# Identity products among the modulation products, the second value fold moved there, and half 1's z products moved ahead of the scan

### What does this kernel compute?

```python
mod = (_silu(L0_c) @ L0_wmod).reshape(8, 6, 1, -1)      # "modulation products", for layer 0 and again for layer 1
h = _layernorm(x) * (1 + ca) + sa
v = einsum('bthl,ld->bhtd', (h @ Wv_down).reshape(b, t, H, L), Wv_up)  # the kernel folds Wv_down with Wv_up, in two halves
x = x + ga * attention(h)                                # 16 heads, exact softmax with row maxima
...
h = _layernorm(x) * (1 + ca) + sa                        # layer 1
xr, z = split(h @ W_in.T)                                # 512 inner columns each
xs = _silu(conv(xr));  dt = _softplus(...)
state = exp(dt * a) * state + dt * xs * b_sel            # the scan: 16 states, 512 channels
x = x + ga * ((y * _silu(z)) @ W_out.T)
h = _layernorm(x) * (1 + cb) + sb                        # "norm steps"
x = x + gb * butterfly_ffn(h)
```

### Which lines change?

Three edits. First, 11 products of the bf16 identity with four copies of itself (512 columns, result unused, into PSUM bank 4) stand between the modulation products, the second half of the value fold comes right behind them instead of in step 0 of the maxima, and 4 more identity products follow. Second, half 1's four z products stand between the front part and the scan on TensorE, in banks 2 and 3, and ScalarE copies each z tile behind an exp(dt a) of round 0, where both were threaded into the scan before. Third, the norm of half 0 begins 0.2 rounds sooner, its application and everything behind it stands 0.1 to 0.2 rounds later.

```diff
--- before.py
+++ after.py
@@ -120,10 +120,10 @@
     TO_SCALE = [qj for qj in ORDER if way(*qj) != "added"]
     MIXED = ((0, 3), (1, 3))
     TILE_ORDER = (0, 1, 3, 2, 4, 5, 6, 7)
-    AT_Z, Z_BANK, AT_BENT = (2.5, 5.5, 8.5, 11.5), 3, (29.0, 29.5, 30.0, 30.5)
+    AT_BENT = (29.0, 29.5, 30.0, 30.5)
     AT_YG = (17.5, 18.2, 18.9)
     AT_YT, AT_OUT = (17.8, 18.5, 19.3, 20.1), (18.9, 19.7, 20.5, 21.3)
-    AT_LN, AT_UP, UP_STEP = 22.4, 24.7, 0.8
+    AT_LN, AT_UP, UP_STEP = 22.2, 24.9, 0.8
 
     Z_BANKS, Z_PLACE, Z_STEP = (2, 3), 90, 4
     XR = R + 2 * S
@@ -997,7 +997,7 @@
 
             def keep_z(i):
                 wait(z_psum, i + 1)
-                z_kept.step(A(z_tiles[i], whole(Z_BANKS[i % 2] if i < TH else Z_BANK), ACT.Copy))
+                z_kept.step(A(z_tiles[i], whole(Z_BANKS[i % 2]), ACT.Copy))
 
             def gates_of_x():
                 for i in range(TH):
@@ -1047,9 +1047,6 @@
             def gates_of_scan():
 
                 for i in range(TH):
-                    yield AT_Z[i] + 0.9
-                    keep_z(TH + i)
-                for i in range(TH):
                     yield AT_BENT[i]
                     if i == 0:
                         wait(yg_ready, TH)
@@ -1061,11 +1058,11 @@
                     yield AT_YT[k] + 0.3
                     turned_gated(k)
                 for i in range(TH):
-                    yield AT_LN + 0.5 + 0.2 * i
+                    yield AT_LN + 0.8 + 0.2 * i
                     wait(ln_ready[3][0], 1)
                     (ln_even, ln_odd)[i % 2][3][0].step(A(normal[3][i], X[:, i], ACT.Identity,
                                                           bias=norm[:, 5, i:i + 1], scale=norm[:, 4, i:i + 1]))
-                yield AT_LN + 1.9
+                yield AT_LN + 2.2
                 norm_turned(3, 0)
                 for f in range(FT):
                     yield AT_UP + UP_STEP * f + 0.6
@@ -1083,6 +1080,8 @@
                     if s == 0:
                         wait(dt_ready[h], d + 1)
                     a_ready.step(A(whole(A_BANKS[n % 2]), dt_t[:, d, half_cols(h)], ACT.Exp, scale=a_neg[:, s:s + 1]))
+                    if q == 0:
+                        keep_z(TH + d)
                     if d == 0 and q >= 2:
                         scale_states(q - 2, 2)
                     if d >= 2 and q:
@@ -1558,6 +1557,12 @@
         @block.tensor
         def _(pe):
             mm, tr = nc.tensor.matmul, nc.tensor.transpose
+            def keep_busy(bank, times):
+
+                for _ in range(times):
+                    mm(PS[:, bank, :].rearrange("p (a n) -> p a n", a=4), identb[:, :],
+                       identb[:, :].unsqueeze(1).broadcast_to([P, 4, P]), start=True, stop=True)
+
             def modulation(out, l, kind, k):
 
                 for kk in range(CT):
@@ -1647,7 +1652,11 @@
                 for n in range(2):
                     for k in range(CT):
                         last = modulation(mod_cols[:, b, n, k:k + 1], l, kind + n, k)
+                        if (b, n, k) != (len(MOD_ROWS) - 1, 1, CT - 1):
+                            keep_busy(4, 1)
             last.then_inc(ev("mod_psum"), 1)
+            fold_of_values(1)
+            keep_busy(4, 4)
 
             def values(i):
 
@@ -1892,8 +1901,10 @@
 
             def gate_of_x(i):
 
-                if i >= 2:
+                if i % TH >= 2:
                     wait(z_kept, i - 1)
+                elif i >= TH:
+                    wait(d_read[1], i - TH + 3)
                 else:
                     wait(w_con_ready, FT // 2)
                 for k in range(CT):
@@ -1943,11 +1954,11 @@
                         times_v(g - LAG, part_of)
                     if maxima and MAX_PER_STEP * j + 2 + part_of < MAXES:
                         scores_for_max(hg * MAXES + MAX_PER_STEP * j + 2 + part_of)
-                if st == 0:
-                    fold_of_values(1)
             advance(parts, DONE - 1)
 
 
+            for i in range(TH, NT):
+                gate_of_x(i)
             wait(d_read[0], TH)
 
             def sum_states(q, j):
@@ -1958,12 +1969,10 @@
                 i, bank, m = h * TH + j, SUM_BANKS[h][j], TO_SCALE.index((q, j))
                 if s == 0:
                     if h == 0:
+                        wait(z_kept, NT)
                         wait(dt_ready[1], DTL)
-                        wait(d_read[1], TH)
                     elif j == 3:
                         wait(yg_ready, TILE_ORDER.index(3) + 1)
-                    else:
-                        wait(z_kept, NT)
                     if (h, j) not in MIXED:
                         wait(d_read[h], TH)
                         mm(whole(bank), ident[:, :], y_s[:, i], start=True, stop=False)
@@ -2054,21 +2063,6 @@
                               start=(f == 0), stop=(f == FT - 1))
                 res_psum.step(last)
 
-            def gates_of_scan():
-
-                for i in range(TH):
-                    yield AT_Z[i]
-                    if i == 0:
-                        wait(d_read[1], TH)
-                    wait(z_kept, TH + i)
-                    for k in range(CT):
-                        at = (TH + i) * P
-                        last = mm(whole(Z_BANK), hT[:, k, at:at + P], w_in1[:, k, DI:2 * DI],
-                                  start=(k == 0), stop=(k == CT - 1))
-                        if k == 0:
-                            yield AT_Z[i] + 0.5
-                    z_psum.step(last)
-
             def turns_of_scan():
 
                 for k in range(TH):
@@ -2081,14 +2075,14 @@
                     yield AT_OUT[k]
                     for _ in output(k):
                         yield AT_OUT[k] + 0.25
-                yield AT_LN + 1.4
+                yield AT_LN + 1.8
                 norm_half(3, 0)
                 for f in range(FT):
                     yield AT_UP + UP_STEP * f
                     for _ in up(0, f):
                         yield AT_UP + UP_STEP * f + 0.4
 
-            parts = due([gates_of_scan(), turns_of_scan(), steps_of_scan()])
+            parts = due([turns_of_scan(), steps_of_scan()])
             for q in range(ROUNDS):
                 wait(h_ready, (q + 1) * DTL)
                 for n, j in enumerate(TURNS):
```

### What does the profiler show before the change?

One profiled execution on the slowest core, in us unless ns is written; L12 is line 12 of the kernel. 1 busy time (PEld: TensorE's weight loads), 2 busy tenths in 40 slices (PEclk: granted clock), 3 DMA queues, 4 the chain that ended last, 5 costly groups with the idle time before them and its releaser, 6 DMA issues. The chain is left out here.

```text
span 586.9 us, 9766 instructions; the slowest of 8 cores (581.7 to 586.9 us)
## 1 busy us (share of the span) xinstructions
PE 511.6 (87%) x3814; PEld 328.9 (56%) x3814; DVE 401.1 (68%) x655; ACT 317.9 (54%) x465; POOL 299.7 (51%) x245
## 2 busy tenths in 40 slices
PE   2999898999999999998998598888888578788997
PEld 2955765555555776665443255454456344447846
DVE  3346577989899312447737879999998888894101
ACT  1313113443435768664557668889876677865230
POOL 1000150999999102012024388999997989931200
PEclk9999689999999999999999779999999999999999
DMA  8964574400000000000010212122211211000011
GB/s 212 255 220 128 178 214 167 150 4 2 3 2 2 4 2 2 2 2 0 3 37 0 56 37 54 49 43 55 54 36 37 37 36 37 19 0 1 0 37 36
DMA packets 22195, 32.47 MB, mean 55 GB/s; under 512 B 4515, under 2 KB 13219, under 8 KB 22147
## 3 DMA queue, kind: packets, MB, share of 16 engines
q1 hardware_dynamic: 20918, 30.73, 19.5%
q10 hardware_dynamic: 1232, 1.12, 0.6%
HBM read 24.25 MB, written 1.21 MB: 43 GB/s over the span
## 5 line engine op out<-in xcount | busy, mean ns | idle before, releaser
L833 POOL TENSOR_TENSOR arena<-arena 128x1024 f32<-128x1024 f32 x44 | 103.5, 2365 | 15.5 <-DVE arena L1430 14.5
L1019 ACT ACTIVATE arena<-PS 128x1024 f32<-128x1024 f32 x72 | 73.6, 1024 | 68.8 <-PE PS L1738 52.1
L2100 PEld LDWEIGHTS PS<-ident,arena 128*128 128x128 f32 x512 | 59.6, 144 | 82.7 <-issue 34.5
L2100 PE MATMUL PS<-ident,arena 128*128 128x128 f32 x512 | 75.0, 283 | 34.8 <-ACT z_first L1038 19.5
L1302 DVE TENSOR_REDUCE slots<-PS 128x1 f32<-128x512 f32 (+3 forms) x152 | 93.0, 659 | 17.4 <-PE PS L1728 15.5
L1085 ACT ACTIVATE PS<-arena,a_neg 128x512 f32<-128x512 f32 x128 | 87.7, 688 | 12.3 <-DVE arena L1530 10.9
L1530 DVE TENSOR_TENSOR_SCAN arena<-PS,carry,arena 128x512 f32<-128x512 f32 x64 | 79.0, 1270 | 11.6 <-ACT PS L1085 11.6
L1530 DVE TENSOR_TENSOR_SCAN arena<-PS,arena 128x512 f32<-128x512 f32 x64 | 74.0, 1208 | 4.3 <-ACT PS L1085 4.2
L1725 PE MATMUL PS<-arena 96*128 96x512 bf16 (+3 forms) x192 | 58.4, 341 | 6.0 <-DVE slots L1302 2.2
L1738 PE MATMUL PS<-arena 99*128 99x128 bf16 x576 | 55.4, 219 | 0.0
L833 POOL TENSOR_TENSOR arena<-arena,cos 128x1024 f32<-128x1024 f32 x20 | 47.4, 2368 | 10.8 <-DVE arena L1530 10.8
(11 more groups left out here) (245 smaller groups left out, 919.8 us busy)
## 6 DMA issues: line engine op xcount, KB each, us to landing
arena<-b_d SPq DMA_DIRECT2D x22, 256.0 KB, 3.7
arena<-arena SPq DMA_DIRECT2D x22, 192.0 KB
cos<-b_d SPq DMA_DIRECT2D x10, 256.0 KB, 3.7
arena<-arena SPq DMA_DIRECT2D x22, 64.0 KB
z_first<-in_x SPq DMA_DIRECT2D x2, 512.0 KB, 8.0
arena<-in_WqT SPq DMA_DIRECT2D x1, 1024.0 KB, 11.7
arena<-in_WkT SPq DMA_DIRECT2D x1, 1024.0 KB, 14.2
w_in<-in_WvT SPq DMA_DIRECT2D x1, 1024.0 KB, 17.2
```

The lines of the kernel that those rows point to most:

```text
L833: u_ready.step(pool.tensor_tensor(u_r[u % UPAIRS], dtx[:, 2 * p:2 * p + 2, half_cols(h)], bb[q % BRING].unsqueeze(1).broadcast_to([P, 2, H ...
L1019: ins = A(pT[g % P_RING], PS[:, 2 * (g % 2):2 * (g % 2) + 2, :].rearrange("p a n -> p (a n)"), ACT.Exp, scale=SCALE)
L2100: last = tr(PS[:, TURN_BANKS[j % 2], d * P:(d + 1) * P], h_r[q % HROUNDS][:, d, j * P:(j + 1) * P], ident[:, :])
```

### How fast was the old version?

| what | value |
|---|---|
| time, median of 3 runs | 591.44 us (590.86 to 593.82) |
| the profiled execution's own time | 588.93 us |
| its span, slowest core (core 1) | 586.9 us |
| spans of the 8 cores | 581.7 to 586.9 us |
| mean granted TensorE clock | 0.971 to 0.974 |
| busy: TensorE, VectorE, ScalarE, GpSimd | 87%, 68%, 54%, 51% of the span |
| one exp(dt a) of 128x512 on ScalarE (line 1085) | 688 ns, 128 of them |
| the scan, by the timeline of VectorE's first scan | from 329.91 us |

### Did it help?

The edit saved 0.59% of the run time.

| | before | after |
|---|---|---|
| median of the 20 executions of each in the comparison | 593.2 us | 589.89 us |
| after / before | | 0.9941 (95% interval 0.992 to 0.9961) |
| mean over executions of the cores' mean span | 585.9 to 586.3 us | 581.5 us |
| the same of the slowest core | 590.6 to 590.8 us | 587.6 us |
| the same of the fastest core | 582.2 to 582.8 us | 576.4 us |

On 591.44 us the ratio is 588.0 us: 3.5 us won, where 5.9 were forecast. (The two values of before in the span rows come from the two later series of runs.) In some executions of either kernel the cores of a die stand at a lower clock and the time is longer, as cores 0 and 1 do from 324 to 484 us in the profiled execution of the kernel after; this is no part of the change, so ratios and mean spans leave such executions out, and rows behind 324 us are read from cores 2 to 7, most of all from core 7.

What follows compares the result with a forecast made beforehand. TensorE at half clock was taken to set the pace at the start of attention until 78 us, and to slow the scan's start. 591.4 - 4.3 - 1.9 = 585.2, stated as 585.5 us, range 581.5 to 590.0.

Steps and rivals of the forecast that it cites:

- the step that was given nothing: Half 0's norm steps, moved in the scan: claimed to change the time by 0 us.
- 4.3 us at the front: Start of attention: step 1 begins 3.3 us sooner, and about 1 us more is won up to 78 us at full clock.
- 1.9 at the scan's start: Start of the scan: 3 us won by a full clock, less 1.1 us for the z copies, net 1.9 us.
- The sum: Front: at full clock, 11 identity products add 2.3 us, 4 more 0.8, the fold 1.8; step 0's scores take 1.3.
- The strongest rival: Front at half clock, step 1 2 us later; with z copies' 1.1 us, 594.5 us; chance of slower 0.08.
- 3.3 were forecast: Front: step 1 of attention begins at about 71.5 us instead of 74.81, 3.3 us won.
- the 2.3 of the sum: Front: 11 identity products, an estimated 0.21 us each at full clock, add 2.3 us to the modulation.
- not by 1.1 us: Start of the scan: four z copies on ScalarE between the first exponentials put the scans back by about 1.1 us.
- the 3 that were forecast: Start of the scan: at full clock the early turns halve and VectorE's exponential waits mostly go, 3 us won.

### Why was the prediction right in its direction and too large?

**The main cause of the win is the step that was given nothing.** The forecast was 585.5 us, 5.9 us below 591.4; measured was a ratio of 0.9941 (0.992 to 0.9961), 588.0 us, 3.5 won. With half 0's norm steps moved alone, the kernel took 0.9929 of the time before (0.9894 to 0.9963): 4.2 us, the whole win. The step that failed is "moving the norm steps I take as 0". Most of the price stood in the trace of before: in core 7 ScalarE waited 2.9 us for GpSimd's norm factors up to 463.9 us, and the exponential and the scaling behind it in its order kept VectorE idle for 1.84 us and TensorE for 3.23. That round of the scan went from 8.8 to 5.4 us, and rounds 20 to 31 together from 80.7 to 75.2. 1.5 of these 5.5 us came back behind the last scan, where the clock now falls for 3.4 us in most cores. Both places that the forecast did pay for, 4.3 us at the front and 1.9 at the scan's start, gave nothing, so that the direction came out right was luck.

**The front, forecast to win 4.3 us, wins nothing in the slowest core.** The sum held the clock for full through the identity products, the fold and step 0 of the row maxima, and it was not: it fell in all eight cores, in five among the modulation and identity products (at 62.2 us in core 7, with one identity product 0.38 us long before and 0.59 behind it), in three only behind them. The Trainium skill, "TensorE: Matmul & The Clock Gate", Part 1, describes the gate as one that releases the clock for activity and takes it back for lack of it. In this trace a TensorE that the profile shows as busy for 5.00 of 5 us lost the clock right behind them, so the busy share of the profile did not foretell the fall. The strongest rival, that everything up to step 1 runs at half clock and step 1 begins 2 us later, came in part: in five cores step 1 began 16.5 us behind the first modulation product, 0.6 later than before, but the clock was back by then. In the three where the clock held longer it began 1.0 to 2.6 us sooner, where 3.3 were forecast. The 11 identity products cost 1.4 us in these, not the 2.3 of the sum. By the ninth of the 152 row maxima that VectorE takes from the scores, the kernel after was 0.6 us ahead by the median and up to 3.8. Without any identity product it took 0.9951 (0.9913 to 0.9988), against 0.9941 with them, and the ninth maximum was 2.9 us sooner than before: the moved fold makes this gain. The unused products keep the clock up longer in some cores and cost more than they give in the others.

**What became of that gain.** It was lost again further on, in three ways. With the identity products and the moved fold alone the kernel took 1.0042 (1.0007 to 1.0076). The first is a transfer. The maxima are taken in four groups of 38, and the first group was ready up to 3.8 us sooner, so its transfers were issued 2.2 to 6.3 us behind a load of 1 MB on the same queue, where it had been 7.0 to 9.8; TensorE waited up to 4.8 us for them, and the stretch from maximum 38 to 76 took 36.8 to 39.6 us instead of 30.6 in three of eight cores. With the transfers issued ahead of that load the wait was gone but for 0.2 us in one core. The Trainium skill, "DMA: Bandwidth & Descriptors", section "Queues, rings and completion order", says that each DMA engine consumes a ring's descriptors in order; by that, a small transfer behind a large one starts late, and the traces agree: 4.8 us of waiting when it was issued 2.4 us behind the load, 0.2 at most when it was issued ahead of it. The second is a fall of the clock 2.8 to 3.2 us behind maximum 38, ahead of any such wait: three cores with these two edits alone, five in the kernel after. The third is the split of the third group's maxima. Two short VectorE instructions (0.21 and 0.28 us where GpSimd leaves them alone) ended about 0.1 us behind a GpSimd product each, and took 1.2 and 1.9 us in a core that had lost nothing before; TensorE waited 1.6 to 2.9 us for them in all eight cores, 0.56 in all eight before, and the stretch from maximum 114 to 152 took 32.1 to 35.6 us instead of 31.0. This loss stayed when the transfers went first, 32.1 to 35.6 us again, and the time was 0.9998 (0.996 to 1.0036). The new order without the two edits made the same loss, 32.0 to 35.2 us, and took 1.0043 (1.0002 to 1.0084).

**The start of the scan, forecast at -1.9, came out at 0.** With the z products and their copies moved alone the kernel took 1.0002 (0.9973 to 1.0031). The cost was mis-sized. The z copies put the scans back not by 1.1 us but by 3.4, because each copy waits for its product, and products of 1.8 us each (7.13 us for four) then pace the exponentials behind the copies. Rounds 1 to 15 won back 3.4 us in the kernel after, about the 3 that were forecast; but the clock was not held: it is 0.66 from 336 to 346 us in core 7, and the fall is 6.8 us long instead of 13.7. How much of the 3.4 us is due to the clock, and how much to the z products that no longer stand in the scan, is not shown.

**The slowest of eight cores sets the time.** The forecast took what one core wins for what the kernel wins. The cores' mean span fell from about 586.1 to 581.5 us, 4.6 us, the fastest core's by about 6.1, the slowest's by only 3.1, to 587.6. With the norm steps moved alone the mean was 582.6 and the slowest core 587.5: the other two edits won about 1 us more in the mean core and nothing in the slowest. The second fall of the clock, in no core of the profiled execution before and in six after, strikes cores unequally. It came in all eight without the identity products, in five with the identity products and the moved fold alone.

**What stays open.** What decides whether the clock falls right behind maximum 38 is not known. It fell 2.4 to 3.2 us behind it, with no wait for a DMA ahead of the fall, in three cores of the kernel with the transfers first, in one core each of the kernels with the z products alone, the norm steps alone and the order of the transfers alone, and in the cores named above. From 4.0 us before maximum 38 to 2.4 behind it TensorE was busy 0.75 of the time in every one of these cores, and just so in the cores that kept the clock. Nor is it shown why the clock falls at the end of the scan, and whether the norm's earlier start or its later use alone would do was not tried. The ratios of the three edits alone multiply to 0.997 against the measured 0.994; the intervals are wide enough for both.

### What carries over to other kernels?

Look for the wait that sits on an engine which several others wait for: 2.9 us of ScalarE's waiting for a small result of GpSimd went with 3.4 us of the round it fell in, and 0.3 rounds more between the norm and its use (0.2 sooner, 0.1 later) took it away. Before a stage is made faster, see which transfers it triggers, what then stands ahead of them in their queue, and which work of another engine its small instructions will now meet. And when the slowest of several cores is the metric, ask of a gain whether every core gets it.

### What did the runs show of the hardware that was not expected?

- Bf16 products of 512 columns between fp32 products of one column kept the clock only in part. In 15 of 24 cores it fell 7.5 to 8.9 us behind the first modulation product, in the other 9 at 4.5 to 5.7 us, with TensorE busy all the time up to the fall; before it fell 4.3 to 5.5 us behind it. The stretch at half clock went from 13.7 to between 3.4 and 10.2 us; with the fold moved and no such products it was 10.2 in six of eight cores.
- In one core a pause of a few microseconds cost about twice its length. TensorE waited 4.8 us for a transfer in core 2 of the kernel with the identity products and the moved fold alone, its clock stayed at half for 13.7 us, and the stretch from maximum 38 to 76 was 9.0 us longer than before.
- A VectorE instruction on 32x128 elements in SBUF, 0.21 to 0.28 us long when alone, took up to 2.5 us beside GpSimd's products of 128x1024. In the eight traces of eight cores 288 of the 512 such instructions took over 0.5 us, and each of these ended 0.07 to 0.15 us behind the end of a GpSimd instruction.
- Eight cores with the same program and the same busy share around maximum 38 differed in whether the clock fell, and in their spans by up to 12 us.
